# Memsets in place of waits between the gathers, a new order of attention's steps, and eight repeated products in each round

**Profile.** How to read it: one execution, slowest core, us unless ns; L and a number is a source line. 1 busy time by engine, 2 the same in 40 slices (tenths; PEclk the granted TensorE clock), 3 DMA queues, 4 the chain that set the end, 5 groups by cost and what they waited for, 6 DMA issues and landing times. The chain is left out here.

```text
span 5746.9 us, 159851 instructions
## 1 busy us (share of the span) xinstructions
PE 5010.6 (87%) x49582; PEld 3405.1 (59%) x49582; DVE 4395.6 (76%) x13500; ACT 2286.6 (40%) x5686; POOL 3123.3 (54%) x3144
## 2 busy tenths in 40 slices
PE   3688998888998999738996999998899996899995
PEld 1355555555555555426775677774577774577773
DVE  7577777777777777788996888884688886788886
ACT  3333333333333333324442444445444444444442
POOL 2477777777777777560000655550555552555551
PEclk9777667777667666557776999999999998999996
DMA  3544444444444444343334433343433335533336
GB/s 128 159 123 119 118 116 121 117 120 119 119 115 116 117 113 115 95 131 104 92 92 124 121 117 118 118 111 109 138 114 117 117 117 135 155 117 117 117 117 163
DMA packets 541998, 688.37 MB, mean 120 GB/s; under 512 B 217072, under 2 KB 427905, under 8 KB 541722
## 3 DMA queue, kind: packets, MB, share of 16 engines
q0 software_dynamic: 140208, 338.71, 21.4%
q1 hardware_dynamic: 401692, 348.45, 20.2%
HBM read 619.25 MB, written 67.52 MB: 120 GB/s over the span
## 5 line engine op out<-in xcount | busy, mean ns | idle before, releaser
L744 POOL DMA_INDIRECT at_kv<-kv_tab,at_idx x1568 | 1595.7, 1018 | 541.6 <-issue 377.6
L2254 ACT ACTIVATE ag_msg<-ag_pair 128x768 bf16<-128x768 f32 x1200 | 940.2, 809 | 1307.3 <-PE ag_pair L2184 1304.5
L2193 PE MATMUL ag_sum<-ag_hot,ag_msg 128*128 128x240 bf16 x10800 | 1266.5, 267 | 1.1 <-DVE ag_msg L2123 1.0
L2193 PEld LDWEIGHTS ag_sum<-ag_hot,ag_msg 128*128 128x128 bf16 x10800 | 983.8, 98 | 332.5 <-issue 286.5
L2068 POOL DMA_INDIRECT ag_spill<-g_tab,ag_idx x600 | 581.2, 969 | 1089.1 <-DMA ag_idx<-spill_tab 579.0
L2075 POOL DMA_INDIRECT ag_spill<-g_tab,ag_idx x750 | 710.7, 948 | 350.1 <-PE ag_pair L2184 205.1
L2106 DVE TENSOR_SCALAR ag_hot<-iota_win,ag_node 128x240 bf16<-128x240 bf16 x4350 | 900.4, 293 | 0.0
L2184 PE MATMUL ag_pair<-xs,ag_pick 128*32 128x384 bf16 x14400 | 755.4, 330 | 62.8 <-DVE ag_pick L2096 62.7
L2123 DVE CAST ag_msg<-ag_pair 128x768 bf16<-128x768 f32 x600 | 571.8, 953 | 159.3 <-PE ag_pair L2184 153.9
L2184 PEld LDWEIGHTS ag_pair<-xs,ag_pick 128*32 128x32 bf16 x14400 | 302.6, 96 | 320.2 <-issue 149.7
L2096 DVE TENSOR_SCALAR ag_pick<-ag_pick,iota_p 128x1024 bf16<-128x1024 bf16 x450 | 216.0, 480 | 264.6 <-DMA ag_pick<-slot_tab 264.6
(11 more groups left out here) (330 smaller groups left out, 8137.1 us busy)
## 6 DMA issues: line engine op xcount, KB each, us to landing
ag_pick<-slot_tab SPq DMA_DIRECT2D x150, 768.0 KB, 4.3
rk_hi_bc<-hi_tab SPq DMA_DIRECT2D x50, 896.0 KB, 4.7
at_attr<-attr SPq DMA_DIRECT2D x196, 128.0 KB
at_qd<-q_tab SPq DMA_DIRECT2D x1568, 12.0 KB
at_kv<-kv_tab,at_idx POOLq DMA_INDIRECT x1568, 2.8
ag_spill<-g_tab,ag_idx POOLq DMA_INDIRECT x1350
tr_dv<-dinv_tab SPq DMA_DIRECT2D x72, 256.0 KB
g_tab<-xs SPq DMA_DIRECT2D x48, 384.0 KB
```

The lines of the kernel that those rows point to most:

```text
L744: nc.gpsimd.indirect_dma_start(kv[:, s.slot, ch, :], None, env["kv_tab"], bass.IndirectOffsetOnAxis(ap=idx[:, s.slot, ch:ch + 1], axis=0)) ...
L2193: last = nc.tensor.matmul(sum_ps[k][:, 0:WIN], row[:, part * DIM:(part + 1) * DIM], hot[:, k, ch, :], start=first and part == 0, stop=end ...
L2254: nc.scalar.activation(msg[:, p % 4, :, :], pair_ps[p % 3][:, :, 0:3 * DIM], ACT.Copy).then_inc(copied[p], 1)
```

**Starting point.**

| | before |
|---|---|
| time, median of 3 | 5749.55 us (5736.79 to 5759.54) |
| profiled execution | 5748.68 us |
| span of its trace | 5746.9 us |
| TensorE busy | 5010.6 us (87%) |
| VectorE busy | 4395.6 us (76%) |
| ScalarE busy | 2286.6 us (40%) |
| GpSimd busy | 3123.3 us (54%) |
| 1400 to 1800 us (attention): busy TensorE, VectorE, GpSimd | 360.99, 298.84, 298.21 us of 400 |
| the same stretch: granted clock of TensorE, share of DMA | 0.67, 0.43 |
| 3700 to 4700 us (mostly aggregation): busy TensorE, granted clock | 958.99 us of 1000, 0.98 |

**Task.**

```python
h = jnp.maximum(_layernorm(x), 0.0)
q, k, v = ((h @ W.T).reshape(N, 8, 16) for W in (Wq, Wk, Wv))
scores = jnp.einsum('ehc,ehc->eh', q[dst], k[src]) / np.sqrt(C) + edge_attr @ We.T
ex = jnp.exp(scores - segment_max(scores, dst)[dst])
alpha = ex / segment_sum(ex, dst)[dst]
x = x + segment_sum(v[src] * alpha[:, :, None], dst).reshape(N, 128)
h = jnp.maximum(_layernorm(x), 0.0)
# three times: h @ W, rows taken at src, scaled by norm, summed by dst, then relu and batch norm
x = x + gcn(h)
```

**Modification.** In attention, `pace` goes. Behind each gather GpSimd now fills one of two strips of 8 partitions by 448 elements with zeros, and a gather waits only for the fill behind the gather two before it. The aggregations' gathers get the same strips, and their waits for picked pairs go. On VectorE, TensorE and ScalarE the steps of attention are put in another order, for which some results move to other places in PSUM and `ml` gets a second buffer. TensorE repeats eight products of 512 columns a round: `stay_busy` makes four whose results are overwritten, and the two `mask` steps run three times each instead of once.

```diff
+REST = 448
-        ml = tile("ml", [P, HEADS])
+        ml = tile("ml", [P, 2, HEADS])
+        rest = tile("rest", [HEADS, 2, REST])
...
                 def gather(s):
                     pool.wait_ge(idx_in[s.slot], 16 * s.use)
                     s.freed(pool, msg_made, SLOTS)
                     for ch in range(C):
-                        pace(s, ch)
+                        if not (isinstance(s.n, int) and s.n * C + ch < 2):
+                            pool.wait_ge(rested, C * s.nth - (C + 1 - ch))
                         alone(pool)
                         nc.gpsimd.indirect_dma_start(
                             kv[:, s.slot, ch, :], None, env["kv_tab"],
                             bass.IndirectOffsetOnAxis(ap=idx[:, s.slot, ch:ch + 1], axis=0)
                         ).then_inc(kv_in[s.slot][ch], 16)
+                        nc.gpsimd.memset(rest[:, ch % 2, :], 0.0).then_inc(rested, 1)
...
                 steps(dve, sh.BLOCKS, SLOTS, [
-                    (3, run_max(0)), (3, run_max(1)), (3, own_max), (2, products), (3, above_score),
-                    (4, scale_nodes), (4, load_bases), (3, node_max), (2, add_up), (3, load_first), (4, shrink),
-                    (3, raise_max), (2, add_bias), (4, merge), (0, place_one), (0, hot_one),
-                    (3, messages), (3, fall_short)], w)
+                    (2, products), (3, run_max(0)), (3, run_max(1)), (3, own_max), (4, fall_short), (2, add_up),
+                    (2, add_bias), (4, load_bases), (0, hot_one), (3, above_score), (4, scale_nodes), (3, node_max),
+                    (3, messages), (4, shrink), (4, merge), (0, place_one), (3, load_first), (3, raise_max)], w)
...
+                def stay_busy(s):
+                    pe.wait_ge(place_copied, s.nth if isinstance(s.n, int) and s.n == sh.BLOCKS - 1 else s.nth + 1)
+                    for _ in range(4):
+                        nc.tensor.matmul(ps_turn[:, :].rearrange("p (h e) -> p h e", e=P), identb[:, :],
+                                         miss_b[:, s.slot, :].unsqueeze(1).to_broadcast([P, HALF, P]), start=True,
+                                         stop=True, skip_group_check=True)
...
                 steps(pe, sh.BLOCKS, SLOTS, [
-                    (2, mask(0)), (2, mask(1)), (3, spread_max), (3, near_max), (4, spread_scale), (4, put_nodes),
-                    (3, turn_near), (1, spread_q), (2, bias), (3, turn_max), (2, turn_scores), (3, give_back),
-                    (2, spread_scores), (0, turn_hot), (0, turn_place), (3, sum_up)], w)
+                    (2, stay_busy), (2, mask(0)), (2, mask(1)), (3, spread_max), (3, near_max), (2, mask(0)),
+                    (2, mask(1)), (2, turn_scores), (1, spread_q), (2, mask(0)), (2, mask(1)), (4, spread_scale),
+                    (4, put_nodes), (3, turn_near), (2, spread_scores), (1, bias), (3, sum_up), (0, turn_hot),
+                    (0, turn_place), (3, turn_max), (3, give_back)], w)
...
                 steps(act, sh.BLOCKS, SLOTS, [
-                    (3, exp), (4, copy_count), (3, scale_exp), (3, copy_max), (2, copy_scores), (0, cast_place),
-                    (3, gain_exp), (0, copy_hot), (0, copy_place), (0, widen_hot)], w)
+                    (4, gain_exp), (2, copy_scores), (3, exp), (4, copy_count), (0, widen_hot), (0, cast_place),
+                    (0, copy_hot), (0, copy_place), (3, copy_max), (3, scale_exp)], w)
...
                 for o in range(TAIL_C):
-                    s.freed(pool, picked[(1, 2, 3, 5)[o]], 1)
+                    if not (isinstance(s.n, int) and s.n * GATHER_C + o < 2):
+                        pool.wait_ge(rested, GATHER_C * s.nth - (GATHER_C + 1 - o))
                     alone(pool)
                     nc.gpsimd.indirect_dma_start(
                         spill[:, k, o, :], None, table,
                         bass.IndirectOffsetOnAxis(ap=idx[:, k, o:o + 1], axis=0)).then_inc(tail_in[k], 16)
+                    nc.gpsimd.memset(rest[:, (k + o) % 2, :], 0.0).then_inc(rested, 1)
```

More of the change, by code:

```diff
@@ L635, in attend @@
         mt_ps, back_ps, mbt_ps = ps_max[:, 64:72], ps_max[:, 72:80], ps_max[0:HEADS, 128:256]
-        sf_ps = ps_scale[:, 0:128]
+        sf_ps = ps_node[:, 144:272]
         me_ps, bias_ps = ps_scale[:, 384:448], ps_scale[:, 448:512]
         hot_ps, place_ps, sct_ps = ps_turn[:, 0:128], ps_turn[:, 128:256], ps_turn[:, 256:384]
-        num_ps, den_ps = ps_node[:, 256:384], ps_node[AUXD:AUXROWS, 384:512]
+        num_ps, den_ps = ps_node[:, 272:400], ps_node[AUXD:AUXROWS, 0:128]
         made, we_in, tables, moved = (sem(s) for s in ("made", "we_in", "tables", "moved"))
@@ L646, in attend @@
         hot_widened, place_cast = sem("hot_widened"), sem("place_cast")
+        rested = sem("rested")
         (hot_made, hot_turned, hot_copied, place_made, place_turned, place_copied, bias_made, q_spread, prod_made,
@@ L718, in _ @@
                 pool.wait_ge(tables, w + 1)
[L720 to L736, removed]
                 def gather(s):
@@ L792, in add_bias @@
                     dve.wait_ge(bias_made, s.nth)
+                    s.freed(dve, m_spread, 1)
                     nc.vector.tensor_tensor(sc[:, s.slot, :], qk[:, :], bias_ps, ALU.add).then_inc(sc_made, 1)
@@ L797, in run @@
                         dve.wait_ge(bc_made[j], s.nth)
-                        s.freed(dve, short_made, 1)
-                        nc.vector.tensor_reduce(ml[:, HALF * j:HALF * (j + 1)],
+                        s.freed(dve, short_made, 2)
+                        nc.vector.tensor_reduce(ml[:, s.slot % 2, HALF * j:HALF * (j + 1)],
                                                 ps_bc[j][:, :].rearrange("p (h e) -> p h e", e=P), AX.X, ALU.max
@@ L807, in own_max @@
                     s.freed(dve, near_made, 1)
-                    nc.vector.tensor_tensor(md[:, :, :], ml[:, :].unsqueeze(1).to_broadcast([P, C, HEADS]),
+                    nc.vector.tensor_tensor(md[:, :, :], ml[:, s.slot % 2, :].unsqueeze(1).to_broadcast([P, C, HEADS]),
                                             env["mask_c"][:, :].unsqueeze(2).to_broadcast([P, C, HEADS]), ALU.mult
@@ L856, in fall_short @@
                     s.freed(dve, less_made, 1)
-                    nc.vector.tensor_tensor(short[:, :], back_ps, ml[:, :], ALU.subtract).then_inc(short_made, 1)
+                    nc.vector.tensor_tensor(short[:, :], back_ps, ml[:, s.slot % 2, :], ALU.subtract).then_inc(short_made, 1)
                 def scale_nodes(s):
@@ L869, in shrink @@
                 def shrink(s):
-                    dve.wait_ge(scale_spread, s.nth)
+                    dve.wait_ge(placed, s.nth)
                     dve.wait_ge(den_scale_made, s.nth)
@@ L917, in spread_scale @@
                     pe.wait_ge(scale_made, s.nth)
-                    pe.wait_ge(above_made, s.nth if isinstance(s.n, int) and s.n == sh.BLOCKS - 1 else s.nth + 1)
+                    pe.wait_ge(nodes_made, s.nth)
+                    pe.wait_ge(count_copied, s.nth)
                     nc.tensor.matmul(sf_ps, sel_feat[:, :, :].rearrange("h d e -> h (d e)"), scale[:, :], start=True,
@@ L1019, in bias @@
                     pe.wait_ge(attr_in[k], 16 * s.use)
-                    s.freed(pe, above_made, 1)
-                    if not (isinstance(s.n, int) and s.n < 2):
-                        pe.wait_ge(scaled, 2 * (s.nth - 2))
+                    s.freed(pe, sc_made, 1)
+                    s.freed(pe, above_made, 2)
                     for j in range(J):
@@ L2000, in aggregate @@
         copied = [sem(f"copied{k}") for k in range(PAIRS)]
-        summed, added, tail_made, tail_summed = (sem(s) for s in ("summed", "added", "tail_made", "tail_summed"))
+        summed, added, tail_made, tail_summed, rested = (sem(s) for s in ("summed", "added", "tail_made", "tail_summed",
+                                                                          "rested"))
         (late_in, late_row_in, late_hot_made, late_to_made, late_summed, late_done, late_set, late_moved) = (
@@ L2070, in gather @@
                         bass.IndirectOffsetOnAxis(ap=idx[:, k, o:o + 1], axis=0)).then_inc(tail_in[k], 16)
+                    nc.gpsimd.memset(rest[:, (k + o) % 2, :], 0.0).then_inc(rested, 1)
                 s.freed(pool, summed, 2)
                 for o in range(TAIL_C, GATHER_C):
-                    s.freed(pool, picked[(6, 7, 8, 10, 11)[o - TAIL_C]], 1)
+                    if not (isinstance(s.n, int) and s.n * GATHER_C + o < 2):
+                        pool.wait_ge(rested, GATHER_C * s.nth - (GATHER_C + 1 - o))
                     alone(pool)
```

**Predicted.** GpSimd's queue was taken to bound attention, at 2137 us. Half-hidden issue added 430 us there and the aggregations zero, on top of the kernel before; the forecast was 6150 us, between 5830 and 6430.

**Outcome.** Slower: a run takes 8.9% more time than it did.

The changed kernel takes 6261.23 us (median of 8, 6251.28 to 6270.65), the one before in the same comparison 5749.02 us: a ratio of 1.0889, 95% interval 1.0871 to 1.0907. The profiled execution took 6262.09 us, its span is 6260.3 us. That is 512 us lost, 8.9%.

A forecast was written before the change was run, and what follows sets the result against it.

The forecast's parts named there:

- the fills in GpSimd's queue: Attention: GpSimd's queue runs without a pause, so a 0.47 us fill behind each gather adds 199 to 670 us.
- The size in attention: Attention: gathers at 1.64 us each, 13.1 us a round, add 430 us.
- half of the 0.30 us of issue: Attention: the fill hides half of each gather's issue time, giving 1.64 us, between 1.49 (all hidden) and 1.79 (none).
- The waits of `pace`: Attention: removing these waits gives little back, since they seldom held GpSimd's queue; no size given.
- one gather of 1.7 us or more a round: Attention: undisturbed, eight gathers need 10.0 us a round, and one in a round runs 1.7 us or more.
- The two fills it compared: Fills of 8x128 (194 ns) and 128x512 elements (528 ns) put a strip of 448 at 0.47 us.
- The strongest way to the other side: Attention: fills run beside descriptor work, slow gathers go, full clock; round 10.0 us, kernel about 5570 us; chance of faster 0.16.
- The zero for the aggregations: Aggregations: fills behind the gathers were counted as costing zero.
- the room in the queue: Aggregations: nine gathers with fills need at most 15.8 us of the 18.2 us that a span takes.
- the new order and the eight products: Attention: meant for TensorE's clock, they would act behind GpSimd and show nothing.

**Why the prediction was right on attention and wrong on the aggregations.**

**The main cause is the fills in GpSimd's queue, as forecast.** Before the change GpSimd issued attention's gathers almost without a pause, one every 1.25 us where nothing disturbed it. A fill of 0.46 us behind each made that 1.57 us; it would be 1.71 if the gap for issue had not shrunk from 0.30 to 0.16 us. With attention's fills taken out of the changed kernel, and its new order and repeated products kept, attention fell from 2572 to 2095 us and the kernel from 6261 to 5784 us. With the fills alone put into the kernel before, it rose from 5751 to 6139 us. And with a fill of 0.19 us instead of 0.46 the changed kernel took 5738 us.

**The size in attention was right, by a guess that came out.** The forecast was 6150 us, the measured time 6261. The prediction took half of the 0.30 us of issue as hidden behind the fill, 1.64 us a gather on average, and 430 us. No row before the change showed that half; it lay between all and nothing. The trace has 0.16 us of issue left, 2584.4 / 1568 = 1.65 us a gather, and 447 us (440 from first to last gather). The sum itself gives 5750 + 430 = 6180 us; the 30 us by which the forecast lies under it have no term. The Trainium skill, in Perfetto Trace Analysis, section DMA Instruction — SWDGE (GPSIMD), says that the span shown for a transfer issued by GpSimd ends when its descriptors have been written, not when the data has moved. The trace agrees: the span is 0.95 us, and the rows land 2.7 us after the issue. In the timelines a fill starts where that span ends.

**The waits of `pace` gave little back, as forecast, but the sum did not keep to that.** Idle time before the gathers exceeded 0.30 us each by 71 us (541.6 - 1568 x 0.30), and 1.64 us has no term for it. In the changed kernel 27 us above 0.16 each are left. These 44 us are not what the loss of `pace` gave back: with the fills alone and `pace` kept the idle time was the same (275.9 against 277.6 us), and in the changed kernel without attention's fills, which lacks `pace` too, it was as long as before (548.1 us), with waits for free slots in place of those of `pace`.

**Two readings of the rows.** The prediction counted one gather of 1.7 us or more a round; the trace before has 94 in 196 rounds, and the sum, which goes by the mean, does not need the count. The two fills it compared differ in partitions and in length; that the partitions hardly count shows only in a further row, in which 128x128 elements take the same 194 ns as 8x128. The fill measured 0.461 us against 0.47.

**The strongest way to the other side did not come.** Fills that run beside the descriptor work would have left gathers 1.25 us apart; they came 1.57 us apart. Nor did the slow gathers go with `pace`: without it and without fills 116 took more than 1.3 us, against 128 before.

**The zero for the aggregations was wrong, 79 us were lost there.** The step that failed is the room in the queue. The prediction compared at most 15.8 us for nine gathers and fills with 18.2 us that a span of edges was said to take, which was all busy and idle time of GpSimd's gathers over 150 spans. But 579 us of it were three waits for indices ahead of the layers, 565.6 us of them before the first layer began. Without them a span took (2731 - 579) / 150 = 14.35 us. In the changed kernel gathers, fills and gaps, again without the waits for indices, make 2246 / 150 = 14.97 us, and a span starts on average 14.93 to 14.96 us after the one before. The queue, which had been waiting for TensorE, became what TensorE waits for: between 4600 and 5000 us TensorE stood 8.1 us for gathered rows, where the kernel before, between 4200 and 4600 us, shows no wait of TensorE. With no fills in the aggregations the kernel took 6193 us, and with five fills for nine gathers 6201: a span took 14.3 us again, though VectorE's comparisons stayed at 332 ns (293 before).

**That the new order and the eight products would show nothing was nearly right.** With them, and without `pace`, TensorE's granted clock, a mean over its two levels of 1.2 and 2.4 GHz, is higher. Between 600 and 2000 us it was, before (columns: length, busy time and count of TensorE, of its weight loads, of VectorE, ScalarE and GpSimd, granted clock, share of DMA, GB/s):

```profile
600.00:2000.00 1400.00, 1256.66 (x8471) 791.76 (x8470) 1053.82 (x2701) 509.19 (x2055) 1047.44 (x1030) 0.69 0.43 118
```

in the kernel before with attention's fills alone:

```profile
600.00:2000.00 1400.00, 1183.80 (x7143) 749.78 (x7141) 902.72 (x2275) 433.42 (x1734) 1248.89 (x1732) 0.60 0.35 99
```

in the changed kernel:

```profile
600.00:2000.00 1400.00, 1175.65 (x7884) 619.65 (x7882) 899.23 (x2239) 403.80 (x1711) 1250.90 (x1708) 0.80 0.35 98
```

and in the changed kernel without attention's fills:

```profile
600.00:2000.00 1400.00, 1222.32 (x9643) 678.69 (x9641) 1088.88 (x2737) 499.84 (x2085) 1031.57 (x1043) 0.96 0.42 119
```

With a granted clock of 0.96 instead of 0.69, attention without its fills was 37 us shorter than the 2132 before. The gathers still came 1.25 us apart, which makes 10.0 us of a round of 10.7; the rest was long gathers and waits for free slots. The 37 us are not shown to be the clock's: the gathers took 43 us less in sum (1595.7 to 1552.3 us) and the idle time before them 7 us more, so it is the long gathers that cost less. With the fills in place, the new order without `pace` made attention 42 us longer than the old one did, by longer gathers again, 1010 ns on average instead of 983: 103 instead of 49 of them took more than 1.3 us, all of which began while VectorE formed messages. The prediction had zero for both.

The sum: 440 us in attention and 79 in the aggregations, less 6 elsewhere, against 430 and zero.

**What to carry to other kernels.**

An engine that issues transfers can be full while its busy share says 75%: add the issue gaps to the execution, multiply by the number of transfers in a round, and compare with the round. What is put into a full queue is paid, less what it takes from the gaps: here 0.32 us a gather for a fill of 0.46, and 0.05 for one of 0.19. A faster clock elsewhere brings little while the queue sets the pace. Read the room in a queue from the spacing inside the stage, not from totals that hold the waits ahead of a stage.

**What the runs showed of the hardware.**

- GpSimd's gap before a gather is 0.30 us behind another gather and 0.16 us behind a fill, so a fill of 0.19 us puts gathers only 0.05 us further apart.
- Zero fills of 8x128 and of 128x128 elements both take 194 ns, 8x448 takes 461 and 128x512 takes 528: the length counts, the partitions hardly.
- Fills and VectorE's 16-bit comparisons take longer beside each other: the fill took 461 ns in attention and 514 in the aggregations, the comparison 290 ns without fills and 343 with them. The Trainium skill, in SBUF — State Buffer, section Who interferes with whom, names `tensor_scalar` among the operations of VectorE that can take the pair of ports that GpSimd uses, and says that the later of the two then waits for the whole instruction. The trace agrees in direction; that this pair of ports is the cause was not tried apart.
- Some gathers of attention take 1.3 to 2.0 us instead of 0.95: 128 of 1568 before, 103 after, 49 with the fills alone. In all seven kernels here each of them began during VectorE's message product of 128x1024 elements (1.22 us) and ended 0.80 to 0.84 us after that product. So a gather that begins during that product finishes as late as if most of its work came behind the product; by what means stays open, as no run moved or split the product.
